# Rewriting everything behind the attention loop of a Perceiver block

### What does this kernel compute?

```python
# layernorm without weights: (x - mean) / sqrt(var + 1e-5)
x = x + cross_attention(layernorm(x), ctx, mask)       # x: (4, 256, 256), ctx: (4, 4096, 256), 16 heads of 16

h = layernorm(x)                                       # recurrent layer, 16 heads of 16
q, k, v = h @ Wq.T, h @ Wk.T, h @ Wv.T
k = k / max(norm(k of a head), 1e-12)
k_bar = mean(k of a head)
rho = (1 - sigmoid(W_lambda * k_bar + b_lambda)) * sigmoid(W_gamma * k_bar + b_gamma)
for t in range(256):
    S = rho[t] * S + (1 - rho[t]) * outer(v[t], k[t])  # for each head, 16 x 16
    y[t] = q[t] @ S
x = x + y @ Wo.T

h = layernorm(x)                                       # experts
scores = softmax(h @ gate_w.T)                         # 8 experts, the two best weigh
x = x + sum_e weight[e] * (silu(h @ wg[e].T) * (h @ wu[e].T)) @ wd[e].T \
      + (silu(h @ sg.T) * (h @ su.T)) @ sd.T
```

### What does the change do?

- The output weights are centred (their row means are subtracted, and the mean is kept as a 257th column), so that a product with them gives a residual without its mean. The normalised copies of the second and third layer norm are gone: the unnormalised rows are turned and projected, and the inverse deviation is multiplied in afterwards (in `ks`, `v`, `nf`, `x2`, the exponential, `silu` and `cw`).
- The inverse root of the squared key norms is taken on GpSimd as a power over 32 columns, with one Newton step on VectorE, in place of ScalarE's square root, a reciprocal and a Newton step.
- Fourteen heads' output is divided, turned and projected inside the last steps of the loop. Behind it, the last pair is projected undivided from the accumulator and divided afterwards, one query half after the other.
- The decay rows are made by transposing a broadcast column of `rho` (L446 in the kernel before is its transpose), not by a matmul of rows with one head's selector. Queries are no longer spread into one block for each head: the affinities come from matmuls over 32 rows with values of which every other head is zero. ScalarE copies the affinities out of PSUM.
- Two of the four weightings, the scaling of keys and the product `qF` go to GpSimd. The mixing accumulates in two banks, with the front state's part in the same sum.
- Constants, weight sums and columns of the weights are made in the loop's last part, and the small weights are waited for apart from the experts' weights. Between them, `keep_warm` matmuls stand in other numbers.

Of the diff, the new lines of the stages are shown; the old ones are in the listing above.

```diff
+            centre(wx, wout_sb[:, :, :], wsum[:, 0:NC], 1)
+            pool.wait_ge(sem("row_means"), 2)
+            pool.tensor_tensor(wlast[:, 0:D], wlast[:, 0:D], wsum[:, 2 * NC:2 * NC + 1].broadcast_to([P, D]), ALU.subtract).then_inc(sem("centred"), 1)
+            pool.tensor_copy(wlast[:, D:D + 1], wsum[:, 2 * NC:2 * NC + 1]).then_inc(sem("centred"), 1)
+            centre(wo, wo[:, :, 0:D], wsum[:, NC:2 * NC], 3)
+            pool.wait_ge(sem("pv_done"), STEPS)
+            chain(pool.memset(kz[:, :, :], 0.0))
+            inverse_root(2, NQ)
+            pool.wait_ge(sem("v_parts"), 2)
+            pool.tensor_tensor(sm["rn"][:, :], sm["v"][:, :], mhalf[:, 0:1].broadcast_to([P, NQ * H]), ALU.pow).then_inc(sem("key_roots"), 1)
+            pool.wait_ge(sem("kscale_ready"), 1)
+            pool.wait_ge(sem("k_copied"), 2)
+            by_half = lambda t, n: t.rearrange("p (m r e) -> p r m e", r=2, e=n)
+            pool.tensor_tensor(kz[:, :, HD:HD + D].rearrange("p r (m z e) -> p r m z e", z=2, e=HD)[:, :, :, 0, :],
+                               by_half(k_sb[:, OWN, :], HD),
+                               sm["kscale"][:, OWN * H:].rearrange("p (m r) -> p r m", r=2).unsqueeze(3).broadcast_to([P, 2, HP, HD]),
+                               ALU.mult).then_inc(sem("kz_ready"), 1)
+            def weight(j):
+                pool.wait_ge(sem("scan_done"), j + 1)
+                pool.wait_ge(sem("aff_copied"), j + 1)
+                pool.tensor_tensor(dec[j][:, :, :], dec[j][:, :, :], aff[j][:, :, :], ALU.mult).then_inc(sem(f"weighted{j}"), 1)
+            def front_keys():
+                pool.wait_ge(sem("front_scale"), 1)
+                pool.tensor_tensor(kk0[:, :].rearrange("p (h e) -> p h e", e=HD), k_sb[:, 0, :].rearrange("p (h e) -> p h e", e=HD),
+                                   sm["kscale"][:, 0:H].unsqueeze(2).broadcast_to([P, H, HD]), ALU.mult).then_inc(sem("kk0_ready"), 1)
+            def front_queries():
+                pool.wait_ge(sem("since_done"), 2)
+                pool.wait_ge(sem("small_copied"), 1)
+                pool.tensor_tensor(qF[:, :, :], since[:, :, :], qT[:, :, :], ALU.mult).then_inc(sem("qF_ready"), 1)
+            weight(0)
+            front_keys()
+            front_queries()
+            weight(1)
...
+            def most_heads(t):
+                if t == 0:
+                    pe.wait_ge(sem("centred"), 2)
+                    pe.wait_ge(sem("onT_ready"), 1)
+                for c in range(NC):
+                    m = pe.matmul(ps[:, 5 + t, 0:D + 1], onT[:, c, t * P:(t + 1) * P], wx[:, c, :], start=c == 0, stop=c == NC - 1)
+                m.then_inc(sem("x_most"), 1)
...
+                if d == MOST_TURNED:
+                    pe.wait_ge(sem("on_ready"), 1)
+                    turn_tiles("on", 4, on)
+                if MOST_TURNED < d <= MOST_TURNED + NQ:
+                    most_heads(d - MOST_TURNED - 1)
+            keep_warm(WARM["acc"], 4)
+            pe.wait_ge(sem("centred"), 4)
+            pe.wait_ge(sem("columns"), 1)
+            for n, qt in enumerate((OWN, 0)):
+                pe.wait_ge(sem("last_copied"), 1 + n)
+                for g in range(2):
+                    rows = slice(ROWS * g, ROWS * (g + 1))
+                    m = pe.matmul(ps[:, 2 * n + g, 0:D + 2], accS[rows, qt::NQ], wlast[rows, :], start=True, stop=True)
+                m.then_inc(sem("x_last"), 1)
+            keep_warm(WARM["mean"], 4)
+            for n, t in enumerate((OWN, 0)):
+                pe.wait_ge(sem("x1_ready"), n + 1)
                 for c in range(NC):
+                    m = transpose(ps[:, (7, 4)[t], c * P:(c + 1) * P], x1[:, t, c * P:(c + 1) * P], ident[:, :])
+                m.then_inc(sem("x1_turned"), 1)
+                if n == 0:
+                    keep_warm(WARM["turned"], 5)
+            pe.wait_ge(sem("columns"), 2)
+            for n, t in enumerate((OWN, 0)):
+                pe.wait_ge(sem("x1T_ready"), n + 1)
                 for c in range(NC):
+                    m = pe.matmul(ps[:, 5 + t, 0:D + H], x1T[:, t, c, :], ak[:, c, :], start=c == 0, stop=c == NC - 1)
+                m.then_inc(sem("rk_proj"), 1)
+            for g in range(NC):
+                for c in range(NC):
+                    m = pe.matmul(ps[:, 0, g * P:(g + 1) * P], aqT[:, c, g * P:(g + 1) * P], x1T[:, OWN, c, :], start=c == 0, stop=c == NC - 1)
+            m.then_inc(sem("small_proj"), 1)
+            pe.wait_ge(sem("av_half"), 2)
+            for g in range(NC):
+                for par in range(2):
                     for c in range(NC):
+                        m = pe.matmul(ps[:, 1, (2 * g + par) * P:(2 * g + par + 1) * P], av_half[:, par, c, g * P:(g + 1) * P],
+                                      x1T[:, OWN, c, :], start=c == 0, stop=c == NC - 1)
+            m.then_inc(sem("small_proj"), 1)
             for c in range(NC):
+                m = pe.matmul(ps[:, 2, 0:D], x1T[:, 0, c, :], av[:, c, :], start=c == 0, stop=c == NC - 1)
+            m.then_inc(sem("small_proj"), 1)
+            pe.wait_ge(sem("small_copied"), 1)
+            pe.wait_ge(sem("small_copied"), 2)
+            pe.wait_ge(sem("k_copied"), 2)
+            pe.wait_ge(sem("ks_read"), 2)
+            for g in range(NC):
+                for par in range(2):
+                    j = 2 * g + par
+                    for m4 in range(HPB):
+                        rows = slice(32 * m4, 32 * m4 + 32)
+                        m = pe.matmul(ps[:, 3 + m4, j * P:(j + 1) * P], vT[rows, g, par, :], qT[rows, g, :], start=True, stop=True,
+                                      tile_position=(32 * m4, 0))
+                    m.then_inc(sem("affinity"), 1)
+            keep_warm(WARM["gates"], 0)
+            def decay_rows(j):
+                g, par = divmod(j, 2)
+                for m4 in range(HPB):
+                    h = HP * g + 2 * m4 + par
+                    m = transpose(ps[:, (0, 1, 2, 3)[j], m4 * P:(m4 + 1) * P], rho_cut[:, h:h + 1].broadcast_to([P, P]), ident[:, :])
+                m.then_inc(sem("decay_rows"), 1)
+            pe.wait_ge(sem("rho_cut_ready"), 1)
+            decay_rows(0)
+            transpose(ps[0:H, 7, 0:P], sm["rho"][:, 0:H], ident[:, :]).then_inc(sem("rho_turned"), 1)
+            decay_rows(1)
+            pe.wait_ge(sem("small_copied"), 3)
+            decay_rows(2)
+            pe.wait_ge(sem("to_end_ready"), 1)
+            transpose(ps[:, 7, 3 * P:3 * P + H], to_end[:, :], ident[0:H, 0:H]).then_inc(sem("end_turned"), 1)
+            pe.wait_ge(sem("aff_copied"), 4)
+            pe.wait_ge(sem("rho_wide_ready"), 1)
+            for g in range(NC):
+                m = transpose(ps[:, 6, g * P:(g + 1) * P], rho_wide[:, g * P:(g + 1) * P], ident[:, :])
             m.then_inc(sem("rho_turned"), 1)
+            decay_rows(3)
+            keep_warm(WARM["scan"], 4)
+            pe.wait_ge(sem("kk0_ready"), 1)
             for g in range(NC):
+                m = pe.matmul(ps[:, 7, g * P:(g + 1) * P], v_front[:, g * P:(g + 1) * P], kk0[:, g * P:(g + 1) * P],
                               start=True, stop=True)
             m.then_inc(sem("state_made"), 1)
+            keep_warm(WARM["scan"], 4)
+            pe.wait_ge(sem("kz_ready"), 1)
+            def mix(j):
+                g, par = divmod(j, 2)
+                pe.wait_ge(sem(f"weighted{j}"), 1)
+                for m4 in range(HPB):
+                    at = 2 * HD * (HPB * g + m4) + HD * (1 - par)
+                    m = pe.matmul(ps[32 * m4:32 * m4 + 32, 4 + g, 0:P], kz[:, par, at:at + 2 * HD], dec[j][:, m4, :],
+                                  start=par == 0, stop=False, tile_position=(0, 32 * m4), skip_group_check=True)
+                return m
+            mix(0)
+            mix(1)
             pe.wait_ge(sem("state_masked"), 1)
             pe.wait_ge(sem("qF_ready"), 1)
+            pe.matmul(ps[:, 4, 0:P], state[:, 0, :], qF[:, 0, :], start=False, stop=True, skip_group_check=True)
+            mix(2)
+            keep_warm(WARM["scan"], 2)
+            mix(3)
+            pe.matmul(ps[:, 5, 0:P], state[:, 1, :], qF[:, 1, :], start=False, stop=True, skip_group_check=True).then_inc(sem("mixed"), 1)
+            keep_warm(WARM["y"], 1)
+            pe.wait_ge(sem("centred"), 6)
+            pe.wait_ge(sem("yT_ready"), 1)
             for g in range(NC):
+                m = pe.matmul(ps[:, 0, 0:D + 1], yT[:, g, :], wo[:, g, :], start=g == 0, stop=g == NC - 1)
             m.then_inc(sem("y_proj"), 1)
...
+            act.wait_ge(sem("ring_made"), TURN_OF[PAIRS - 2] + 1)
+            act.wait_ge(sem("pv_done"), STEPS)
+            for t in (OWN, 0):
+                copy(accS[:, t::NQ], ps[:, 7, (PAIRS - 1) % 2 * T:(PAIRS - 1) % 2 * T + T].rearrange("p (q t) -> p t q", t=NQ)[:, t, :]).then_inc(sem("last_copied"), 1)
+            for n, t in enumerate((OWN, 0)):
+                act.wait_ge(sem("x1_ready"), n + 1)
```

(153 more changed lines are left out.)

401 lines of the change are left out of this document (108 added, 293 removed).

### What does the profiler show before the change?

The page is one execution under the profiler, slowest core; times in us unless marked ns, Lnnn a source line. Parts: engine busy times, 40 slices in busy tenths (PEclk is TensorE's granted clock), DMA queues, the critical chain, the costliest instruction groups (busy, mean ns, idle before and its releaser), DMA issues.

```text
span 338.4 us, 5894 instructions; the slowest of 8 cores (331.2 to 338.4 us)
## 1 busy us (share of the span) xinstructions
PE 294.8 (87%) x2423; PEld 180.0 (53%) x2423; DVE 211.4 (62%) x325; ACT 177.9 (53%) x230; POOL 32.9 (10%) x38
## 2 busy tenths in 40 slices
PE   7899999798619997999978899899888999899996
PEld 2579766576315554555545454445444444556654
DVE  0665777668817685888868889778880023466251
ACT  1556444211106675677767876767768943630132
POOL 8305422000000000000000000080000000000000
PEclk9999999899955797999999999999999999975899
DMA  6864703160092443541350726503204900000000
GB/s 153 203 179 126 222 16 94 43 113 2 1 155 33 78 75 35 95 91 32 67 95 1 153 38 95 93 2 89 70 2 108 290 25 0 2 0 0 3 0 15
DMA packets 16090, 24.51 MB, mean 72 GB/s; under 512 B 7616, under 2 KB 11584, under 8 KB 14624
## 3 DMA queue, kind: packets, MB, share of 16 engines
q1 hardware_dynamic: 15648, 23.88, 33.4%
q10 hardware_dynamic: 416, 0.26, 0.3%
HBM read 10.79 MB, written 0.13 MB: 32 GB/s over the span
## 4 chain that ended last, share of the span: by engine, by line
PE 58%; DVE 18%; issue 13%; DMA 6%; ACT 3%; SPq 2%; POOL 0%; POOLq 0%; DVEq 0%; ACTq 0%
PE ps L546 16%; PE ps L488 12%; PE ps L531 10%; DVE pm L970 9%; PE ps L482 6%; PE ps L470 6%; DVE pm L973 5%; PE ps L734 2%; DMA wkv_sb<-in_Wkv 2%; PE ps L446 2%; DMA kslot<-kp 2%; DMA ctx_raw<-in_ctxT 1%; ACT pT L835 1%; PE ps L745 1%; SPq L308 1%
## 5 line engine op out<-in xcount | busy, mean ns | idle before, releaser
L835 ACT ACTIVATE pT<-ps 128x1024 f32<-128x1024 f32 x128 | 124.1, 1023 | 53.1 <-PE ps L531 52.9
L970 DVE TENSOR_REDUCE pm<-ps 128x2 f32<-128x1024 f32 x85 | 103.9, 1222 | 27.5 <-PE ps L488 27.3
L488 PE MATMUL ps<-kslot,qall 64*128 64x512 f32 x256 | 73.0, 458 | 27.0 <-DVE pm L970 13.3
L546 PE MATMUL ps<-pT,vall 128*17 128x256 f32 x1024 | 70.2, 393 | 0.0
L973 DVE TENSOR_REDUCE pm<-ps 128x1 f32<-128x512 f32 x86 | 58.9, 685 | 16.7 <-PE ps L488 16.7
L531 PE MATMUL ps<-qall,kslot 64*128 64x256 f32 x512 | 65.2, 319 | 1.9 <-ACT pT L835 1.5
L531 PEld LDWEIGHTS ps<-qall,kslot 64*128 64x128 f32 x512 | 47.2, 195 | 32.7 <-issue 19.9
L488 PEld LDWEIGHTS ps<-kslot,qall 64*128 64x128 f32 x256 | 35.7, 201 | 41.0 <-DVE pm L970 16.8
L546 PEld LDWEIGHTS ps<-pT,vall 128*17 128x17 f32 x1024 | 23.9, 98 | 27.9 <-issue 10.3
L552 PE MATMUL ps<-identb 128*128 128x512 bf16 x103 | 27.4, 417 | 1.8 <-POOL identb L381 1.8
L767 ACT ACTIVATE vall<-ps 128x512 f32<-128x512 f32 x16 | 9.9, 617 | 35.2 <-PE ps L482 35.2
(11 more groups left out here) (186 smaller groups left out, 247.4 us busy)
## 6 DMA issues: line engine op xcount, KB each, us to landing
kslot<-kp SPq DMA_DIRECT2D x72, 128.0 KB, 4.1
ctx_raw<-in_ctxT SPq DMA_DIRECT2D x8, 512.0 KB, 4.7
kslot<-kp SPq DMA_DIRECT2D x42, 64.0 KB, 2.5
gu<-in_guT SPq DMA_DIRECT2D x1, 2304.0 KB, 12.3
wd<-in_downT SPq DMA_DIRECT2D x1, 1152.0 KB, 15.1
wkv_sb<-in_Wkv SPq DMA_DIRECT2D x2, 256.0 KB, 6.0
kslot<-kslot SPq DMA_DIRECT2D x2, 256.0 KB, 5.3
qall<-mt SPq DMA_DIRECT2D x32, 1.0 KB, 2.0
```

Source lines behind the costliest of these rows:

```text
L488: return pe.matmul(ps[:, bank, :], qall[rows, p, qt::NQ], kslot[p % SLOTS][rows, kc * CH:(kc + 1) * CH], start=True, stop=True)
L546: m = pe.matmul(ps[32 * i:32 * i + HD + 1, 7, (p % 2) * T:(p % 2 + 1) * T], vall[:, 2 * p + g, 2 * u + j, :], pT[s % 4][:, i, :], start=u ...
L835: act.activation(pT[s % 4][:, :, :], ps[:, 2 * (s % 2):2 * (s % 2) + 2, :].rearrange("p a (j t) -> p (a j) t", j=2), ACT.Exp, scale=SCALE) ...
L970: dve.tensor_reduce(pm[:, p % 2, :, qt, kc], ps[:, 4:6, :], AX.X, ALU.max).then_inc(sem("ring_read"), 1)
```

### What were the times without the change?

| | |
|---|---|
| time, median of 3 | 342.78 us (341.69 to 342.92) |
| the profiled execution: its time / its span on the slowest core | 340.45 / 338.4 us |
| spans of the 8 cores | 331.2 to 338.4 us |
| busy: PE, DVE, ACT, POOL | 294.8, 211.4, 177.9, 32.9 us |
| last matmul record of the loop ends | 275.2 us |
| first matmul record of the expert products (L734) begins | 322.3 us |
| last VectorE instruction (L1166) begins | 335.8 us |

### What was predicted before the run?

The serial tail from 275.2 to 338.4 us, short operations waiting across engines, was taken as the bound. Gains of 17.6 us minus 1.5 for the loop and 1.5 for the clock left 14.6: 328 us, range 320 to 335.

### Did it help?

Faster: a run takes 4.2% less time than it did.

The changed kernel takes 327.7 us (median of 4, 327.2 to 330.2) against 342.78 us; the ratio is 0.958, 95% interval 0.952 to 0.965. It is faster by 15 us, and the forecast of 328 us stands 0.3 us beside it.

What follows compares the result with a forecast made beforehand.

Steps and rivals of the forecast that it cites:

- The first residual, with fourteen heads already projected: Behind the loop: the sum of the first residual ready at about 279 us instead of 282.7, 3.7 us won.
- The turns and projections put into the loop: In the loop, where TensorE was already 9.44 of 10 us busy: perhaps 1.5 us lost.
- Keys and gates, with the root as a power on GpSimd: First residual to rho, 13.4 us before: about 12.3 us, 1.1 won, with the power estimated at 4.9 us.
- The recurrence: Rho to second residual, 22.0 us before: faster turned columns and two weightings on POOL give about 12.1, 9.9 won.
- The third normalisation: Turning unnormalised rows starts expert matmuls about 1.3 us behind the residual instead of 4.2: 2.9 us won.
- The low clock lasting into the experts: Sparser TensorE work before the experts may carry the lower clock into their first matmuls: 1.5 us taken off.
- The strongest way to a slower kernel: Clock stays lower through the experts; power, loop insertions and DVE waits eat the rest: about 345 us, chance 0.03.

### Why was the prediction right, and which steps of it missed?

The changed kernel took 327.7 us against 342.8; 328 us was forecast. The main cause of the measured gain is the recurrence: from the decays rho to the second residual the kernel before took 19.8 to 22.1 us, the changed one takes 12.9, 8.0 us less in the mean of the cores and over half of all that the tail won. Inside it, the largest part is TensorE's clock. The kernel before made its decay rows by matmuls over 16 partitions, and while these ran without a gap the granted clock fell to 0.50 (1.2 GHz), for 7 to 13 us. With the same matmuls padded with zeros to 128 partitions (and a column of the identity as their selector), the clock stayed at 1.00 on all 8 cores, the stretch took 16.54 us on every core, and the kernel 336.3 us against 340.4 (95% interval of the ratio 0.980 to 0.992). With turned columns in their place the kernel before took 334.7 us against 340.8, and with matmuls of rows over 16 partitions put back into the changed kernel the stretch went from 12.9 to a mean of 19.6 us. So of the 8.0 us, 4.4 went with the 16-partition products, all but some 0.4 of it by the clock (20.9 less 16.54), and 1.0 with the turned columns in place of padded matmuls (16.54 less 15.55).

Of the remaining 2.6 us, 1.2 are GpSimd's share, shown by the run with it back on VectorE (14.09 against 12.9 us). Some 1.5 are read from two rows and were not isolated: VectorE's wait for the output projection behind the last weighting was 4.08 us at the upper clock (in the run with padded rows) and is 2.61 now, with one copy and two products in place of two copies and six products. That is 2.7 us; 0.6 us are given back, since the changed kernel has a low clock of its own behind rho, after its idle wait for the gates; with the root of the keys on ScalarE, which cuts that wait short, the clock stayed at 1.00 and the stretch took 12.36 us. The last 0.5 us are assigned to nothing. These shares come from taking the parts one way; the other way, undone in the changed kernel, the decay rows alone were worth 6.7 us, not 5.4, with a turn and a copy of the rows among them.

The Trainium skill, page "TensorE: Matmul & The Clock Gate", section "Why this matters for your kernels", warns of idle gaps between bursts of matmuls. By that, the trace agrees in the changed kernel: TensorE stood idle for 5.27 us ahead of its first decay rows, and the clock was at 0.50 when it began them. The fall in the kernel before isn't of that kind: TensorE was busy 13.40 of 13.40 us at 0.50, and it had been busy for 3.7 us at 0.96 just ahead; the pause of 1.05 us ahead of that stood in the padded kernel too, where the clock did not fall. The same page's section "Part 4: PE-mode transpose" says that the full clock "doesn't engage" in transpose mode. On one core of the changed kernel the trace doesn't agree: the clock went from 0.50 back to 1.00 between 296.5 and 297.0 us (0.82 there), when TensorE had run transposes alone since its idle spell ended at 293.29 us. With turned columns alone in the kernel before, the clock stayed at 1.00 through rows and scans, with other matmuls among them.

Step by step:

- **The first residual, with fourteen heads already projected: forecast 3.7 us won.** Measured 3.9 us (7.4 to 3.5). Right.
- **The turns and projections put into the loop: forecast 1.5 us lost.** Measured 2.1 us: the last pair went from 15.0 to 17.1 us, and back to 15.1 with this work issued behind the loop. The reason given was that TensorE is nearly full there (9.44 of 10 us busy); the size was too small. Net of what it saves behind the loop the insertion is worth 0.8 us.
- **Keys and gates, with the root as a power on GpSimd: forecast 1.1 us won.** This term failed: the stretch took 13.3 us in place of 13.4. The power over 32 columns was put at 4.9 us from the rows of one and two columns (0.56 and 0.70 us) and took 5.42; the other 0.5 us can't be placed, as the forecast gave this stretch as one count. With the root on ScalarE and a reciprocal the stretch took 8.65 us and the kernel 322.1 us, so this part of the change costs about 5 us and hides in a change that wins.
- **The recurrence: forecast 9.9 us won.** Measured 9.1 us between the slowest cores of the two profiles (22.0 to 12.9) and 8.0 in the mean: the size was nearly right, and that was in part luck. The forecast named faster rows and relief of VectorE, and listed a clock of 0.64 without asking what lowered it (its 18 us also run 1.9 us past the second residual). The relief was worth 1.2 us and turned rows at an unchanged clock 1.0; the clock was worth about 4.
- **The third normalisation: forecast 2.9 us won.** Measured 2.6 us: the first expert product begins 1.5 us behind the second residual, where 1.3 were expected, and before it was 4.2.
- **The low clock lasting into the experts: forecast 1.5 us lost.** It didn't happen: the experts ran at a granted 1.00, and the low level ended some 7 us ahead of the second residual.

The errors have opposite signs, and that the sum came out at 328 is in part luck. The forecast had 14.6 us in all; the stretches give 13.5 on the slowest cores and 12.4 in the mean, and the medians are 15.1 apart. Where it was measured beside two of the other runs, the kernel before took 340.8 and 340.4 us in place of 342.8, so some 2 us of the 15.1 may belong to the chip or the execution.

The strongest way to a slower kernel, the clock staying low through the experts, didn't occur on any core.

### What carries over to other kernels?

Look at the granted clock beside the busy time: where TensorE is busy all the time at 0.50, look at what its matmuls are made of. A product over few partitions can be padded with zeros, or replaced by a transpose of a broadcast column, without more columns, and both kept the clock here while the rows were made. Price an operation that is known from one or two columns at the width it will have before it goes onto a serial path, and in a change of many parts read each stretch by itself: here one part cost 5 us, hidden in a tail that won 12.4 in all.

### What did the runs show of the hardware?

- With matmuls over 16 partitions among its work the granted clock fell to 0.50 while TensorE had no gap, on all 8 cores; with the same count of matmuls of the same columns over 128 partitions, 112 of them zeros, it fell on none (a group of 8 records: 2.07 us against 1.05).
- On one core of the changed kernel the granted clock rose from 0.50 to 1.00 while TensorE ran nothing but transposes, behind a pause of 5.27 us (0.50 in 296.00:296.50, 1.00 in 297.00:297.50).
- A power on GpSimd over 128 partitions took 0.55, 0.72 and 5.42 us for 1, 2 and 32 columns.
- An elementwise product of 128x512 in SBUF took VectorE 0.69 us alone and 1.36 us beside the same product on GpSimd, which took 1.27.
- At the upper level four transposes of 128x128 took 0.60 us, and eight records of a float32 matmul of the same columns 1.05 us.
